# Attention and a quantised feed-forward layer: reordered loop, opening and flush, and one copy over two PSUM banks

### What does this kernel compute?

```
xn = ln(x, g_norm); q = xn @ Wq; k, v = split(xn @ Wkv)        # one k, v for all heads
k = concat([null_k, k]); v = concat([null_v, v])
q = l2norm(q) * q_scale; k = l2norm(k) * k_scale
sim = einsum('bhid,bjd->bhij', q, k) * 8 + relative_bias        # 257 keys
attn = softmax(where(causal, -max, sim))
y = ln(einsum('bhij,bjd->bhid', attn, v) @ Wout, g_out)
xq = fake_quant(y)                                              # one scale for all of y
h = fake_quant(silu(xq @ fq(w_gate).T) * (xq @ fq(w_up).T))     # one scale for all of h
out = x + h @ fq(w_down).T
```

### What does the change do?

The two transposition banks become one PSUM tensor, and ScalarE copies two heads (2 x 384 columns, one from each bank) in one instruction, twice a group in place of four copies. In the loop the y statistics, the y normalisation, the x preparation and parts of the yT copy change places in the lists of VectorE and GpSimd. In the opening the third q quarter and the second batch's x move ahead of the loop, and filler transposes are placed differently. In the flush the last head's normalisation goes to VectorE, the weight rounding moves up, TensorE gets filler transposes, and two of the three residual adds go from GpSimd to VectorE. The core of the diff:

```diff
+        trans = ps("trans", 2)
+        bank += [trans[:, i, :] for i in range(2)]
...
@@ GpSimd
-            for q in range(4):
+            for q in range(3):
                 q_power(q, q)
+            x_power(1)
+            q_power(3, 3)
...
-                if s.first and s.g == 0:
-                    x_power(1)
-                if 1 <= s.at <= GB * B:
-                    normalise(heads(s.at - 1)[2:4])
                 if s.g == 2 and s.prev is not None:
                     y_power(s.prev)
+                if 1 <= s.at < GB * B:
+                    normalise(heads(s.at - 1)[2:4])
+                if s.at == GB * B:
+                    normalise(heads(s.at - 1)[2:3])
...
-                if s.g == 3 and s.b + 2 < B:
+                if s.g == 1 and s.b + 2 < B:
                     x_power(s.b + 2)
...
-            for k in range(3):
-                pool.wait_ge(scaled, k + 1)
-                pool.tensor_tensor(res[:, 4 * k:4 * k + 4, :], res[:, 4 * k:4 * k + 4, :], X[:, 4 * k:4 * k + 4, :],
-                                   ALU.add).then_inc(res_ready, 1)
+            pool.wait_ge(scaled, 2)
+            pool.tensor_tensor(res[:, 4:8, :], res[:, 4:8, :], X[:, 4:8, :], ALU.add).then_inc(res_ready[1], 1)
@@ ScalarE
-            def pT_evac(at, i):
+            def pT_evac(at, pair):
-                g, _, h = heads(at)[i]
-                act.wait_ge(pT_done, g + 1)
+                g, _, h = heads(at)[2 * pair]
+                act.wait_ge(pT_done, g + 2)
                 if at > 0:
                     act.wait_ge(o_done, at)
-                act.copy(pT[:, h % 4, :], trans_ps[h % 2][:, 0:3 * P]).then_inc(pT_ready, 1)
+                act.copy(pT[:, 2 * pair:2 * pair + 2, :], trans[:, :, 0:3 * P]).then_inc(pT_ready, 1)
...
                 if turned is not None:
                     pT_evac(turned, 0)
-                    pT_evac(turned, 1)
                 if s.live:
                     exponent(heads(s.at)[2])
                 if s.made is not None:
                     q_square(s.made, q_ps)
-                if turned is not None:
-                    pT_evac(turned, 2)
                 if s.live:
                     exponent(heads(s.at)[3])
                 if turned is not None:
-                    pT_evac(turned, 3)
+                    pT_evac(turned, 1)
@@ TensorE
-                pe.wait_ge(pT_ready, GH * (at + 1))
+                pe.wait_ge(pT_ready, 2 * (at + 1))
...
-                if g > 1:
-                    pe.wait_ge(pT_ready, g - 1)
+                if g > 1 and g % 2 == 0:
+                    pe.wait_ge(pT_ready, g // 2)
...
                 if s.at == 0:
-                    keep_busy(10)
+                    qT_make(2)
+                    keep_busy(6, misc)
                 if s.live:
                     scores(s, 1, masked)
+                if s.at == 0:
+                    keep_busy(6, misc)
...
+                if summed is not None:
+                    y_products(summed)
+                if s.g == 1 and s.prev is not None:
+                    y_null(s.prev)
                 if s.at == GB * B + 1:
                     for k in range(3):
                         w_turn(k)
                     down_scale_turn()
-                if summed is not None:
-                    y_products(summed)
-                if s.g == 1 and s.prev is not None:
-                    y_null(s.prev)
+                    keep_busy(8, q_ps)
...
                 yT_make(B - 1)
+                keep_busy(8, q_ps)
                 over_partitions(0)
+                keep_busy(12, q_ps)
@@ VectorE, ahead of the loop
+            dve.wait_ge(ld_x, 16)
+            x_stats(1)
             q_norm2(2, 2)
             qT_evac(0, 0, 0)
             q_normalise(1, 1, q_ps0[1])
             q_norm2(3, 3)
             qT_evac(1, 1, 0)
+            q_normalise(2, 2, q_ps0[2])
+            x_normalise(1)
@@ VectorE, group(s)
+                if s.g == 2 and s.prev is not None:
+                    if s.live:
+                        y_stats(s.prev)
                 if s.live:
                     score_pair(heads(s.at)[0:2])
                 if s.g == 0 and s.b > 1:
-                    yT_evac(s.b - 2)
-                if s.g == 2 and s.prev is not None:
-                    y_stats(s.prev)
+                    yT_scale(s.b - 2)
...
-                if s.g == 0 and s.next is not None and not s.first:
-                    x_normalise(s.next)
-                if s.quarter is not None:
+                if s.quarter is not None and s.quarter > 2:
                     q_normalise(s.quarter, s.quarter % 4, q_ps0[s.quarter] if s.quarter < 4 else q_ps)
+                if s.at == 0:
+                    qT_evac(2, 2, 0)
+                if s.g == 2 and s.live and s.prev is not None:
+                    y_normalise(s.prev)
                 if s.at >= 2:
                     oT_copy(s.at - 2)
...
                 if s.live:
                     score_pair(heads(s.at)[2:4])
                     invert(heads(s.at)[0:2])
-                if s.g == 2 and s.prev is not None:
-                    y_normalise(s.prev)
+                if s.b == B - 1 and s.g == 3:
+                    ffn_weights(1)
+                    clip_scales()
+                if s.g == 0 and s.next is not None and not s.first:
+                    x_normalise(s.next)
+                if s.g == 0 and s.b > 1:
+                    yT_absmax(s.b - 2)
...
+                if s.at == GB * B - 1:
+                    last_normalise()
...
                 if s.at == GB * B:
-                    ffn_weights(1)
                     ffn_weights(2)
+                    ffn_weights(3)
                 if s.at == GB * B + 1:
-                    ffn_weights(3)
                     ffn_weights(4)
@@ VectorE, the end
+                if k != 1:
+                    dve.wait_ge(scaled, k + 1)
+                    dve.tensor_tensor(res[:, 4 * k:4 * k + 4, :], res[:, 4 * k:4 * k + 4, :], X[:, 4 * k:4 * k + 4, :],
+                                      ALU.add).then_inc(res_ready[k], 1)
```

More of the change, by code:

```diff
@@ L221, in build, with ps @@
         sds = sb("sds", [P, C])
-        bank = [ctx.enter_context(nc.psum_tensor(f"bank{i}", [P, 512], F32)) for i in range(8)]
+        def ps(name, banks):
+            return ctx.enter_context(nc.psum_tensor(name, [P, banks, 512], F32))
+        bank = [ps(f"bank{i}", 1)[:, 0, :] for i in range(2)]
+        trans = ps("trans", 2)
+        bank += [trans[:, i, :] for i in range(2)]
+        bank += [ps(f"bank{i}", 1)[:, 0, :] for i in range(4, 8)]
         score_ps, trans_ps = bank[0:2], bank[2:4]
@@ L274, in build @@
             "y_max"))
-        f_v, spread, xq_ready, gu_done, gate_ready, h_ready, hmax_ready, hq_ready, down_done, res_ready = (
+        f_v, spread, xq_ready, gu_done, gate_ready, h_ready, hmax_ready, hq_ready, down_done = (
             sem(n) for n in ("f_v", "spread", "xq_ready", "gu_done", "gate_ready", "h_ready", "hmax_ready",
-                             "hq_ready", "down_done", "res_ready"))
-        res_last = sem("res_last")
+                             "hq_ready", "down_done"))
+        res_ready = [sem(f"res_ready{k}") for k in range(3)]
+        res_last, sig_ready, last_normed = sem("res_last"), sem("sig_ready"), sem("last_normed")
         g_max = sem("g_max")
@@ L342, in _ @@
                 if k < 3:
-                    sp.wait_ge(res_ready, k + 1)
+                    sp.wait_ge(res_ready[k], 1)
                 else:
@@ L666, in mlp_turn, with keep_busy @@
                 pe.wait_ge(mlp_a, 2 * layer + 2)
-            def keep_busy(count):
+            def keep_busy(count, ps):
                 for _ in range(count):
-                    pe.transpose(misc[:, 0:P], ident[:, :], ident[:, :])
+                    pe.transpose(ps[:, 0:P], ident[:, :], ident[:, :])
             pe.wait_ge(consts, 3)
@@ L696, in _ @@
             pe.wait_ge(kT_ready, 1)
-            keep_busy(6)
+            keep_busy(6, misc)
             qT_make(1)
-            keep_busy(6)
+            keep_busy(6, misc)
             def w_turn(k):
@@ L800, in turn @@
                 g, par, h = heads(at)[i]
-                pe.wait_ge(normed, 2 * g + 2)
-                if g > 1:
-                    pe.wait_ge(pT_ready, g - 1)
+                if g == H * B - 1:
+                    pe.wait_ge(last_normed, 2)
+                else:
+                    pe.wait_ge(normed, 2 * g + 2)
+                if g > 1 and g % 2 == 0:
+                    pe.wait_ge(pT_ready, g // 2)
                 for k, c0 in enumerate((KEYS1 + 1, P + 2, 1)):
@@ L837, in group @@
                         pe.wait_ge(kT_ready, s.next + 1)
-                    qT_make(s.quarter)
+                    if s.quarter > 2:
+                        qT_make(s.quarter)
                 if s.made is not None:
@@ L1128, in y_normalise, with yT_scale @@
                                       ALU.subtract, ALU.mult).then_inc(y_norm, 1)
-            def yT_evac(m):
+            def yT_scale(m):
```

(37 more changed lines are left out.)

### What did one profiled run look like?

How to read it: one execution, slowest core, us unless ns; L and a number is a source line. 1 busy time by engine, 2 the same in 40 slices (tenths; PEclk the granted TensorE clock), 3 DMA queues, 4 the chain that set the end, 5 groups by cost and what they waited for, 6 DMA issues and landing times.

```text
span 317.3 us, 7259 instructions
## 1 busy us (share of the span) xinstructions
PE 265.6 (84%) x2145; PEld 207.5 (65%) x2146; DVE 241.7 (76%) x972; ACT 226.2 (71%) x771; POOL 209.5 (66%) x397
## 2 busy tenths in 40 slices
PE   0666699999999999999999999999999998736352
PEld 0335488888778787878787878778878876521042
DVE  3887548887887788787878887888788766548995
ACT  1365378898879887987887888778878876416661
POOL 2785467778778877878787878887876865011413
PEclk9999589999999999999999999999999999956957
DMA  6368000000000000000000000000000020000005
GB/s 138 82 165 223 2 1 2 1 2 1 2 3 0 2 3 2 0 3 1 2 0 3 2 2 2 0 3 1 2 2 2 1 70 1 2 0 0 0 0 139
DMA packets 13083, 6.89 MB, mean 22 GB/s; under 512 B 1953, under 2 KB 12913, under 8 KB 13042
## 3 DMA queue, kind: packets, MB, share of 16 engines
q1 hardware_dynamic: 12466, 6.13, 7.8%
q10 hardware_dynamic: 576, 0.26, 0.4%
HBM read 5.31 MB, written 1.07 MB: 20 GB/s over the span
## 4 chain that ended last, share of the span: by engine, by line
PE 62%; DVE 19%; issue 5%; ACT 2%; POOL 0%; DVEq 0%; POOLq 0%; ACTq 0%
PE bank L776 15%; PE bank L805 11%; PE bank L793 11%; PE bank L746 9%; DVE score L1104 5%; PE bank L641 5%; PE bank L657 4%; DVE hmax L1212 2%; DVE oT L1254 2%; DVE yn L1127 2%; DVE oT L1095 2%; DVE prob L1239 1%; PE bank L753 1%; DVE ost L1118 1%; PE bank L627 1%
## 5 line engine op out<-in xcount | busy, mean ns | idle before, releaser
L521 ACT ACTIVATE prob<-score,negmax 128x258 f32<-128x258 f32 (+1 forms) x256 | 114.6, 452 | 32.8 <-DVE negmax L1104 32.4
L412 POOL TENSOR_SCALAR prob<-prob,rrow 128x258 f32<-128x258 f32 (+1 forms) x256 | 108.6, 442 | 44.2 <-DVE rrow L1112 41.5
L1104 DVE CUSTOM_DVE_ANT_0 score<-bank,bias 128x258 f32<-128x258 f32 (+1 forms) x256 | 76.6, 354 | 29.3 <-PE bank L776 26.5
L531 ACT COPY pT<-bank 128x384 f32<-128x384 f32 x128 | 57.8, 477 | 15.2 <-PE bank L805 15.2
L776 PE MATMUL bank<-kT,qT 64*128 64x258 f32 (+1 forms) x512 | 60.9, 357 | 2.3 <-DVE negmax L1104 1.9
L776 PEld LDWEIGHTS bank<-kT,qT 64*128 64x128 f32 x512 | 45.2, 190 | 18.2 <-DVE negmax L1104 9.5
L805 PE MATMUL bank<-ident,prob 128*128 128x128 f32 x384 | 55.1, 280 | 1.0 <-ACT pT L531 1.0
L369 POOL TENSOR_TENSOR rq<-qn,neghalf 128x8 f32<-128x8 f32 x32 | 54.1, 1692 | 2.7
L805 PEld LDWEIGHTS bank<-ident,prob 128*128 128x128 f32 x384 | 43.5, 142 | 9.8 <-issue 1.9
L793 PE MATMUL bank<-pT,val 128*64 128x256 f32 (+1 forms) x512 | 48.7, 332 | 0.9 <-ACT pT L531 0.8
L521 ACT ACTIVATION_READ_ACCUMULATOR prob<-score,negmax 128x1 f32 x256 | 49.0, 191 | 0.0
(11 more groups left out here) (159 smaller groups left out, 339.3 us busy)
## 6 DMA issues: line engine op xcount, KB each, us to landing
bias<-relative_table SPq DMA_DIRECT2D x8, 256.0 KB, 5.0
out_dram<-prob SPq DMA_DIRECT2D x4, 256.0 KB, 2.9
X<-in_x_dram SPq DMA_DIRECT2D x1, 896.0 KB, 12.0
prob<-in_L_cond_Wq_dram SPq DMA_DIRECT2D x1, 512.0 KB, 5.3
wout<-in_L_cond_Wout_dram SPq DMA_DIRECT2D x1, 512.0 KB, 13.2
prob<-in_L_ffn_w_down_dram SPq DMA_DIRECT2D x1, 176.0 KB, 2.5
X<-in_x_dram SPq DMA_DIRECT2D x1, 128.0 KB, 4.7
prob<-in_L_ffn_w_gate_dram SPq DMA_DIRECT2D x1, 128.0 KB, 2.1
```

Of the source, the lines that this page charges most:

```text
L412: pool.tensor_scalar(prob[:, par, h, cols], prob[:, par, h, cols], rrow[:, par, h, t:t + 1], 1.0, ALU.mult, ALU.mult).then_inc(normed, 1)
L521: act.activation(prob[:, par, h, cols], score[:, h % 4, cols], ACT.Exp, scale=-1.0, bias=negmax[:, par, h, t:t + 1], accum_out=rowsum[:, p ...
L531: act.copy(pT[:, h % 4, :], trans_ps[h % 2][:, 0:3 * P]).then_inc(pT_ready, 1)
L1104: dve.tensor_tensor_reduce(score[:, h % 4, c0:c0 + w], ps[:, c0:c0 + w], bias[:, h, 0:w], -1.0, -3.0 * NEG, ALU.add, ALU.min, negmax[:, pa ...
```

### How long did it take before?

| | |
|---|---|
| time, median of 3 runs | 320.58 us (320.12 to 321.36) |
| profiled execution | 319.06 us, span 317.3 us |
| mean granted TensorE clock | 0.942 of full speed |
| TensorE matmul busy | 265.6 us (84%) |
| TensorE weight load busy | 207.5 us (65%) |
| VectorE busy | 241.7 us (76%) |
| ScalarE busy | 226.2 us (71%) |
| GpSimd busy | 209.5 us (66%) |

### Faster or slower?

Change in run time: -2.6%.

The changed kernel takes 311.85 us (median of 4 runs, 311.29 to 313.60) against 320.49 us before; the ratio is 0.9736, with a 95% interval of 0.9693 to 0.9779. The profiled execution took 311.29 us, its span is 309.4 us against 317.3 us. The range of the prediction holds the time; its sum did not come about in the way that it was written.

A forecast was written before the change was run, and what follows sets the result against it. TensorE was taken to pace the main loop (busy 29.95 of 31.00 us a batch). 320.6 - 6 (loop) - 3 (opening) - 3.5 (flush) + 0.5 (adds) + 0.5 (pair copies) = 309.1 us; range 303.5 to 315.

The forecast's parts named there:

- The opening, forecast at 3 us: Opening: earlier second-head-quarter transposes, filler and x normalisation give 3 us, half of VectorE's 2.42 us hole and slow clock.
- The loop, forecast at 6 us: Main loop: reordering removes TensorE's waits for normalised y (3.3 us) and before q transposes (6 x 0.56); 6 off.
- The pair copy, forecast as free in the loop and 0.5 us in the flush: Loop: counted as nothing, TensorE having q work meanwhile; flush: nothing to hide behind, 0.5 us more.
- the way to the other side: All 32 groups: pair copy holds both banks, TensorE waits some 0.3 us twice, 19 us, near 328 us; slower 0.04.
- The flush and what follows, forecast at 3.5 us: Flush: weight rounding moved from ahead of the y products, filler transposes keeping the clock up; some 3.5 us gained.
- The residual adds, forecast to cost 0.5 us: Two adds on VectorE instead of GpSimd: about 0.7 us each, partly regained without GpSimd's disturbance; 0.5 us lost.

### Why was the prediction right in its time, and where its sum was wrong?

**The main cause of the 8.6 us.** (7.85 us between the two profiled spans.) Three things moved off the chain at the two ends of the kernel. In the opening, the stretch from the first score products of the first group of heads to those of the second fell from 8.46 to 4.80 us: TensorE's two transposes of the next batch's x used to wait 3.67 us for VectorE's q copy, which stood behind the x normalisation and 1.24 us of q weight work; now they are done ahead of that. With the opening put back alone it took 8.21 us again and the kernel 315.91 us. In the flush, the y products no longer stand behind the rounding and turning of the feed-forward weights: they started 2.47 us after VectorE's copy of the last values and now start 0.04 us after it. The stretch from the last group's first scores to the maximum of y over the partitions fell from 24.48 to 21.59 us, and with that order put back alone (fillers kept) it rose to 25.22 us and the kernel took 317.18 us. And filler transposes keep TensorE at its full clock of 2.4 GHz into the first gate and up products, worth 0.96 us; without the flush's 28 fillers these products ran at 1.2 GHz, 0.43 us each, and the kernel took 313.31 us. The steady loop, in which most of the time is spent, gave 1.0 us.

**The sum against the time.** The forecast took 11.5 us off and 8.6 came, 7.85 of them in the profiled spans. By these spans the loop gave 5.0 us less than its term, the flush and what follows 0.85 us more than its 3.5 less 0.5, and the residual adds cost nothing instead of 0.5 us. The time lies within the range because the range was some 6 us wide on either side; it does not speak for the largest term, which was wrong.

**The opening, forecast at 3 us as half of an idle stretch of 2.42 us on VectorE and of the slow clock behind it: right in size, by another path.** It gave 2.9 us, 3.66 us in the first group, less a first score product that came 0.62 us later, for which no cause in the code is known, and 0.15 us in the second group. The gain came ahead of the idle stretch that the forecast named: in the second group, where that stretch lies, nothing was gained, and TensorE's idle time there is 2.86 us, where it was 1.42. The slow clock did not go away: the eight score matmuls run in 0.93 us instead of 1.66, but the transposes behind them still took 1.47 us for six. That the size came out was in part luck. With the same work on the chain up to there, one run of a kernel that differs only later kept the full clock (0.81 us for the same six) and did the second group in 9.73 us instead of 11.13. The changed kernel itself was granted 0.955 to 0.976 of full speed on average in its four runs. The Trainium skill, in "TensorE: Matmul & The Clock Gate", section "What's actually happening", says that how many matmuls run slow at a kernel's start varies from run to run of one and the same kernel; the spread of the four runs agrees that the clock varies, and no trace here shows it for the start.

**The loop, forecast at 6 us: this term failed.** The prediction counted TensorE's two waits a batch, for the normalised y (3.3 us in all) and 0.56 us ahead of the q transposes, as gained once the order put the work earlier. The wait for y vanished, but in the same group TensorE now waits 1.02 us ahead of the k transposes: a batch's third group went from 7.95 to 8.22 us. The new order had also put the x statistics and the x power of a later batch (GpSimd, 0.2 + 0.7 us) just ahead of that group, where GpSimd does in a row the q power of 1.67 us, the y power, the normalisation and the k power, and VectorE's y normalisation, k scaling and q copy wait for them in turn. With the x work back in the fourth group the third took 7.17 us and the kernel 308.46 us. The wait ahead of the q transposes vanished too, and the first of a batch's four groups fell from 7.88 to 7.22 us, but not for the reason given, VectorE's order, in the main: with the x work back in the fourth group, just ahead of it, the first took 7.65 us, so 0.43 of the 0.66 us came from moving that work and 0.23 from the rest. The prediction read the idle time of TensorE and not what its releaser's own inputs would wait for.

**The pair copy, forecast as free in the loop and 0.5 us in the flush: too low in the loop.** One copy of 768 columns takes 791 ns, two of 384 took 860 ns back to back, so ScalarE saves 0.07 us a pair, and it wasn't the limit. In exchange it starts only after the second head's transposes, and both banks are closed until it ends. Where TensorE has a q product to make meanwhile that costs under 0.1 us in most groups and 0.12 to 0.16 us in a few; in the groups without one it waits 0.98 us instead of 0.33. The pair copy alone, in the kernel before, gave 323.13 us (ratio 1.0104, 1.0065 to 1.0144); taken out of the changed kernel, the loop fell by 2.26 us. In the flush it cost 0.8 us in the kernel before and 0.2 us in the changed one. So the way to the other side that the prediction named, a wait for the pair copy in every group, was the right mechanism, but long waits show in 4 groups and not in 32. From the two sizes of copy, (791 - 477) / 384 = 0.82 ns a column and 163 ns that don't depend on the size. The Trainium skill, "ScalarE: Activation LUTs", section "What ACT_TABLE_LOAD costs", gives 0.833 ns an element and 186 ns for an activation with immediate operands, and an overlap of some 93 ns between two in a row. These copies agree with the first, are 23 ns under the second, and show an overlap of 94 ns (860 ns for two of 477); the measured numbers are used here. By these rows a merged pair can save no more than 163 - 94 = 69 ns.

**What the loop left over.** The pair copy took 2.26 us of it and the x work's place 3.33 us; with the 1.02 us gained that is 6.6 us, near the 6.7 us of the two waits before the change. This sum supposes that the two don't disturb each other; both taken out at once wasn't run. That it meets the two waits is in part chance: with the x work back the third group is 0.78 us shorter than before, where the wait was 0.49, and the first 0.23 us, where it was 0.56.

**The flush and what follows, forecast at 3.5 us with 0.5 lost to the pair copy: close in size, and the clock's part was misread.** It gave 2.89 + 0.96 = 3.85 us, the pair copy's cost included. The forecast gave as reasons the order and fillers that keep the clock up. The order moved the y products 2.43 us forward and the fillers gave the 0.96 us of the gate products. The slow y products are another matter. Without the fillers and with the new order they ran at a granted clock of 1.00, but so they did with the old order and no fillers when the pair copy alone was put in (0.89 us at 1.00 instead of 1.59 us at 0.52). So their slow clock, and with it 1.36 us in the profiled execution of the kernel before, depended neither on the order nor on the fillers; it fell in one execution and not in another behind the same two idle stretches of TensorE (1.38 and 0.52 us). Why is open. How much of the 2.89 us is this chance can't be told from single executions; the order's own 2.4 us does not hang on it. That VectorE normalises the last head in place of GpSimd was not put back alone, so its part is open too.

**The residual adds, forecast to cost 0.5 us: they cost nothing.** From the second maximum to the end of the last add it is 11.74 us after and 11.81 before. Before, VectorE's last three roundings took 2.19 us on the chain and its last add 1.63 us, while GpSimd added; now 1.19 and 0.69 us. The two adds put on VectorE, forecast at 0.7 us each, took 0.69 us and, beside the one left on GpSimd, 1.26 us. This is read from the two profiled executions; no run put the adds back alone. The Trainium skill, "SBUF — State Buffer", section "SBUF: two separate sides", says that a VectorE operation with two SBUF inputs and a GpSimd operation that reads SBUF exclude each other; the add of 1.26 us beside GpSimd's, against 0.69 us alone, agrees.

### What carries over to other kernels?

When a wait of the busiest engine is taken out by moving work, follow the lists of all engines that feed the next thing it waits for: here 0.9 us of GpSimd's work, moved two groups ahead, cost 1.05 us in the group behind its new place and gave 0.43 us in the group behind its old one, while the wait that was removed was 0.49 us. A copy over two PSUM banks was no gain here, where two single copies already overlapped, for it gave up the double buffering; the long waits stayed away only where TensorE had a q product to make meanwhile. The ends of a pipelined kernel can be worth more than its loop, 6.7 of 7.85 us here: work that nobody needs yet (weights of the next part) must not stand ahead of the last products of this one.

### What did the runs show of the hardware?

A VectorE rounding of 512 columns from SBUF to int8 took 0.40 us alone and 0.73 us beside GpSimd's add (2.19 us for three). TensorE's clock fell in one run and not in another behind the same idle 2.86 us, and the second group took 9.73 or 11.13 us. Behind the same idle 1.38 and 0.52 us in the flush the last y products took 1.59 us in one run and 0.89 us in another. These are single executions; that the work taken out of the second group in the faster of the first two has no part in it is read from the chain, not tested.
